# One-core state-space and attention block: attention's first tile before the last pass's tail, gates summed by a scan

**Trace summary.** The page is one execution under the profiler, slowest core; times in us unless marked ns, Lnnn a source line. Parts: engine busy times, 40 slices in busy tenths (PEclk is TensorE's granted clock), DMA queues, the critical chain, the costliest instruction groups (busy, mean ns, idle before and its releaser), DMA issues. The chain is left out here.

```text
span 710.2 us, 10738 instructions
## 1 busy us (share of the span) xinstructions
PE 552.3 (78%) x3436; PEld 434.6 (61%) x3436; DVE 562.9 (79%) x840; ACT 482.0 (68%) x925; POOL 495.1 (70%) x483
## 2 busy tenths in 40 slices
PE   5866988977796898789689876578866777988953
PEld 3335656766665777776567665467743566777842
DVE  3066999996998898799499879989932498999950
ACT  2349879997979699797879979879812324543321
POOL 1013898798998779889487989969942746777212
PEclk9877999999999998999899999999985999999875
DMA  5041423213432131344212143424110100100000
GB/s 166 10 142 41 149 93 104 83 60 105 136 108 98 52 100 65 105 129 129 66 63 87 60 130 116 128 69 115 35 31 15 30 15 16 31 16 16 30 16 30
DMA packets 43867, 53.11 MB, mean 75 GB/s; under 512 B 5346, under 2 KB 22948, under 8 KB 43812
## 3 DMA queue, kind: packets, MB, share of 16 engines
q1 hardware_dynamic: 42676, 52.41, 24.2%
q10 hardware_dynamic: 1136, 0.02, 0.1%
HBM read 47.70 MB, written 2.62 MB: 71 GB/s over the span
## 5 line engine op out<-in xcount | busy, mean ns | idle before, releaser
L441 POOL TENSOR_TENSOR hC<-h,c_all 128x512 f32<-128x512 f32 x256 | 340.7, 1351 | 73.2 <-DVE h L901 27.6
L1254 PE MATMUL p_y<-ident,hC 128*128 128x128 f32 x1024 | 162.5, 286 | 22.9 <-POOL hC L441 18.0
L616 ACT ACTIVATE dA<-delta,a_neg 128x512 f32<-128x512 f32 x256 | 168.4, 712 | 9.0 <-DVE h L901 8.8
L901 DVE TENSOR_TENSOR_SCAN h<-dA,p_tr 128x512 f32<-128x512 f32 x128 | 149.5, 1200 | 24.9 <-ACT dA L616 11.7
L607 ACT ACTIVATE duB<-duT,b_tok 128x256 f32<-128x256 f32 x384 | 162.8, 497 | 0.7 <-issue 0.4
L901 DVE TENSOR_TENSOR_SCAN h<-dA,h_last,p_tr 128x512 f32<-128x512 f32 x128 | 156.0, 1258 | 7.2 <-POOL hC L441 3.9
L1254 PEld LDWEIGHTS p_y<-ident,hC 128*128 128x128 f32 x1024 | 125.6, 147 | 50.7 <-POOL hC L441 35.8
L1243 PE MATMUL p_tr<-ident,duB 128*128 128x128 f32 x768 | 124.5, 290 | 37.8 <-ACT duB L607 27.9
L1243 PEld LDWEIGHTS p_tr<-ident,duB 128*128 128x128 f32 x768 | 94.7, 149 | 75.8 <-ACT duB L607 41.2
L1160 PE MATMUL p_a<-xnT,w_conv 128*128 128x512 f32 x128 | 63.5, 596 | 1.4 <-ACT yg L565 1.4
L844 DVE TENSOR_TENSOR p_tr<-z_exp,b_all 128x512 f32<-128x512 f32 x64 | 59.2, 926 | 0.0
(11 more groups left out here) (152 smaller groups left out, 857.7 us busy)
## 6 DMA issues: line engine op xcount, KB each, us to landing
c_all<-bc_scratch SPq DMA_DIRECT2D x128, 256.0 KB, 3.2
b_all<-bc_scratch SPq DMA_DIRECT2D x32, 256.0 KB, 3.6
x_in<-in_L_attn_a_x_dram SPq DMA_DIRECT2D x4, 512.0 KB, 5.0
x_res<-in_L_attn_a_x_dram SPq DMA_DIRECT2D x8, 256.0 KB, 4.2
xa<-xs SPq DMA_DIRECT2D x8, 256.0 KB, 2.7
out_dram<-ob SPq DMA_DIRECT2D x8, 256.0 KB, 2.3
h<-in_L_attn_a_conv_w_dram SPq DMA_DIRECT2D x1, 512.0 KB, 6.8
bc_scratch<-xdbl SPq DMA_DIRECT2D x4, 128.0 KB, 3.0
```

The source lines that it names most:

```text
L441: pool.tensor_tensor(hC[:, k, :], h[:, k, :], c_all[:, q % NC, :], ALU.mult).then_inc(s_hC, 1)
L616: nc.scalar.activation(dA[:, q % NQ, dt, :], delta[:, first:first + HALF], ACT.Exp, scale=a_neg[:, dt * NS + i:dt * NS + i + 1]).then_inc( ...
L901: nc.vector.tensor_tensor_scan(h[:, k, :], dA[:, q % NQ, dt, :], p_tr[:, k, :], h_last[:, v - HU:v - HU + 1] if half else 0.0, ALU.mult, A ...
L1254: last = nc.tensor.matmul(p_yT[:, at:at + P], hC[:, k, t * P:(t + 1) * P], ident[:, :], is_transpose=True, start=(v % HU == 0 and t % 2 == ...
```

**Old kernel.**

- median of 3 runs: 711.91 us (708.93 to 712.52)
- the profiled execution's own time: 712.14 us
- its span: 710.2 us
- DVE busy: 562.9 us, 79%
- PE busy: 552.3 us, 78%
- POOL busy: 495.1 us, 70%
- ACT busy: 482.0 us, 68%
- mean granted TensorE clock: 0.908

**Computes.**

```python
def mamba(x, W_in, conv_w, conv_b, W_x, W_dt, b_dt, A_log, D, W_out):
    xs, res = jnp.split(x @ W_in, 2, axis=-1)
    xc = causal_depthwise_conv(xs, conv_w) + conv_b
    u = _silu(xc)
    dt, Bm, Cm = jnp.split(u @ W_x, [DT_RANK, DT_RANK + D_STATE], axis=-1)
    delta = jax.nn.softplus(dt @ W_dt + b_dt)
    A = -jnp.exp(A_log)
    def step(h, inp):
        d_t, B_t, C_t, u_t = inp
        h = jnp.exp(d_t[:, :, None] * A) * h + d_t[:, :, None] * B_t[:, None, :] * u_t[:, :, None]
        return (h, jnp.einsum('bdn,bn->bd', h, C_t))
    _, ys = lax.scan(step, h0, (delta, Bm, Cm, u))
    return ((ys + u * D) * _silu(res)) @ W_out

def _cope(query, attn_logits, pos_emb):
    gates = jax.nn.sigmoid(attn_logits)
    pos = jnp.cumsum(gates[..., ::-1], axis=-1)[..., ::-1]
    ...
    return logits_ceil * w + logits_floor * (1.0 - w)

x = x + mamba(_layernorm(x))
x = x + tanh(_layernorm(x) @ weight @ aux_weight1 @ aux_weight2 + bias)
x = x + attention_with_cope(_layernorm(x))   # softmax(logits + _cope) @ v, then @ Wo + bo
x = x + tanh(_layernorm(x) @ weight @ aux_weight1 @ aux_weight2 + bias)
```

**Patch.** The last pass gets a table of its own (AT_END), which puts row 3's half 0 output, second norm, feed-forward and the sum into xs inside the pass, and the bias row of the output projection too. Attention's tile 0 is normalised, turned, projected and multiplied around half 1's gating and output; half 1's second norm and feed-forward stand inside attention's step 0. VectorE takes the last hC product, and tile 0's products of q and k, from GpSimd. The gates of one tile are laid out row, head, reversed position, and are summed by one scan over 256 elements, with a factor of 0 at the start of each group of four. In all passes the turns of du for the second half stand behind xs1 instead of xs3, in one duT buffer instead of two, and the turn of half 0's second norm stands in the next pass (behind unit 5) instead of behind unit 59. Some SBUF tiles are declared in another order (not shown).

```diff
+            if b == NB - 1:
+                return ["yt2", "yt3", "hT0", "duT2", "duT3", "out1", "ffn0", "bo", "yt0", "yt1", "hT1", "out0", "ffn1"]
             if b == NB:
-                return ["ffn0", "yt2", "yt3", "out1", "hT1", "ffn1"]
+                return ["hT0", "ffn0", "yt2", "yt3", "out1", "hT1", "ffn1"]
             return ((["xnT0", "xnT1"] if prep else []) + (["yt2", "yt3"] if carry else [])
-                    + (["xs0", "xs1", "xs2", "xs3"] if prep else []) + ["duT2", "duT3"] + (["out1", "ffn0"] if carry else [])
+                    + (["hT0"] if carry else []) + (["xs0", "xs1"] if prep else []) + ["duT2", "duT3"] + (["xs2", "xs3"] if prep else [])
+                    + (["out1", "ffn0"] if carry else [])
                     + (["xdbl0", "xdbl1", "bt0", "bt1", "z0", "z1", "z2", "z3"] if prep else [])
                     + ["yt0", "yt1"] + (["hT1"] if carry else []) + ["out0"] + (["ffn1"] if carry else [])
-                    + (["gate0", "gate1", "gate2", "gate3", "duT0", "duT1"] if prep else []) + ["hT0"])
+                    + (["gate0", "gate1", "gate2", "gate3", "duT0", "duT1"] if prep else []))
...
-        AT = {"xnT0": 1, "xnT1": 2, "yt2": 3, "yt3": 4, "xs0": (5, 6, 7, 8), "xs1": (9, 10, 11, 12), "xs2": (13, 14, 15, 16),
-              "xs3": (17, 18, 19, 20), "duT2": 21, "duT3": 22, "out1": (23, 24, 25, 26), "ffn0": (25, 27), "xdbl0": (28, 29), "xdbl1": (30, 31),
+        AT = {"xnT0": 1, "xnT1": 2, "yt2": 3, "yt3": 4, "xs0": (5, 6, 7, 8), "xs1": (9, 10, 11, 12), "duT2": 13, "duT3": 14,
+              "xs2": (15, 16, 17, 18), "xs3": (19, 20, 21, 22), "hT0": 5, "out1": (23, 24, 25, 26), "ffn0": (25, 27), "xdbl0": (28, 29), "xdbl1": (30, 31),
               "bt0": 32, "bt1": 34, "z0": 35, "z1": 36, "z2": 38, "z3": 39, "yt0": 41, "yt1": 42, "hT1": 43, "out0": (44, 45, 46, 47),
-              "ffn1": (49, 50), "gate0": 51, "gate1": 52, "gate2": 53, "gate3": 54, "duT0": 55, "duT1": 56, "hT0": 59,
+              "ffn1": (49, 50), "gate0": 51, "gate1": 52, "gate2": 53, "gate3": 54, "duT0": 55, "duT1": 56,
               "skip0": (24, 26), "skip1": (40, 48),
 
               "yg1": 2, "ln1": (10, 13), "norm1": (19, 21), "x1_1": 29, "ln2_1": 30, "yg0": HU + 1, "xdbl_out": (34, 35), "norm2_1": 37,
               "z_out": (39, 40, 42, 43), "zmin": 43, "delta": (50, 51), "x1_0": 51, "ln2_0": 52, "norm2_0": 57,
 
               "rstd1": 15, "rstd2_1": 32, "x2_0": 33, "du": (51, 52), "rstd2_0": 54, "x2_1": 56}
+        AT_END = {**AT, "bo": 29, "yt0": 35, "yt1": 36, "hT1": 39, "out0": (40, 41, 42, 43), "ffn1": (44, 45), "skip1": (46, 48),
+                  "x1_0": 45, "ln2_0": 45, "rstd2_0": 46, "norm2_0": 49, "x2_1": 51, "hT0_end": 49, "ffn0_end": (51, 52), "x2_0_end": 56}
+        TIMES = [AT] * (NB - 1) + [AT_END]
...
                     pool.wait_ge(s_sum, b * NU + v - 3 + SUM0)
-                    pool.tensor_tensor(hC[:, k, :], h[:, k, :], c_all[:, q % NC, :], ALU.mult).then_inc(s_hC, 1)
+                    if prep or v < NU - 1:
+                        pool.tensor_tensor(hC[:, k, :], h[:, k, :], c_all[:, q % NC, :], ALU.mult).then_inc(s_hC, 1)
...
+                    if not prep and v == AT["x2_0_end"]:
+                        add_ffn(b, 0)
 
             rstd1(0)
             rstd1(1)
             for b in range(NB):
                 pool_turn(b)
-            add_ffn(NB - 1, 0)
-            rstd2(NB - 1, 1)
-            add_ffn(NB - 1, 1)
...
                     attn_rstd(1, j - 1, first=(j == 1))
+                else:
+                    add_ffn(NB - 1, 1)
 
             attn_rstd(0, 0, first=True)
             attn_rstd(0, 1)
-            products(0)
+            rstd2(NB - 1, 1)
             attn_rstd(0, 2)
             products(1)
-            pool.wait_ge(c_bo, 2)
+            wait_emptied(pool, NB - 1, "bo")
             for j in range(TT):
                 pool_step(j)
...
             def duT_out(turn, k):
-                first = side(turn if k >= 2 else turn + 1, TT * DI) + 2 * k * DI
+                first = 2 * k * DI
                 take_out(turn, f"duT{k}", duT[:, first:first + 2 * DI], ACT.Copy)
...
                         col = side(b, TT * NS) + (half * TPH + t) * NS + i
-                        first = side(b, TT * DI) + (half * TPH + t) * DI
+                        first = (half * TPH + t) * DI
                         last = nc.scalar.activation(duB[:, q % NQ, t, :], duT[:, first:first + DI], ACT.Copy, scale=b_tok[:, col:col + 1])
...
+                        if due("hT0"):
+                            hT_out(b, 0)
                     if prep:
                         for k in range(4):
                             if due(f"xs{k}"):
                                 xs_out(b, k)
+                    for k in range(2, 4):
+                        if due(f"duT{k}"):
+                            duT_out(b, k)
                     if due("xs3"):
                         if prep:
                             silu_u(b)
                         silu_gate(b)
-                    for k in range(2, 4):
-                        if due(f"duT{k}"):
-                            duT_out(b, k)
                     if carry and due("ffn0"):
                         ffn_out_half(b, 0)
+                    if not prep and due("bo"):
+                        bank = bank_of(b, "bo")
+                        wait_full(act, b, "bo")
+                        nc.scalar.activation(bo_all[:, :], p_a[:, bank, 0:DM], ACT.Copy).then_inc(s_empty[bank], 1)
...
-                    if due("hT0"):
-                        hT_out(b, 0)
-
+                    else:
+                        if due("hT0_end"):
+                            hT_out(NB, 0)
+                        if due("ffn0_end"):
+                            ffn_out_half(NB, 0)
...
-            ffn_out_half(NB, 0)
-            for k in range(2, 4):
-                yt_out(NB, k)
-            hT_out(NB, 1)
-            ffn_out_half(NB, 1)
-
...
                 act.wait_ge(c_L, j + 1)
-                nc.scalar.activation(g[:, :, :, :].rearrange("p s t h -> p (s t h)"), p_tr[:, 0, 0:NB * NB * NH], ACT.Tanh,
-                                     scale=0.5).then_inc(c_th, 1)
+                nc.scalar.activation(g[:, :, :, :].rearrange("p s h r -> p s r h"),
+                                     p_tr[:, 0, 0:NB * NB * NH].rearrange("p (s r h) -> p s r h", r=NB, h=NH), ACT.Tanh, scale=0.5).then_inc(c_th, 1)
...
                 exps(j)
+                if j == 0:
+                    hT_out(NB, 1)
+                    ffn_out_half(NB, 1)
...
+            yt_out(NB, 2)
             normalise3(0)
+            yt_out(NB, 3)
             turned(c_t1, xT3[:, 0, :], c_e1, 0)
+            qk_out(0)
             normalise3(1)
-            qk_out(0)
+            base_out(0)
+            gates(0)
             turned(c_t1, xT3[:, 1, :], c_e1, 1)
             qk_out(1)
-            base_out(0)
-            gates(0)
             normalise3(2)
             for j in range(TT):
...
-                    wait_full(dve, b - 1 + c, f"hT{c}")
+                    wait_full(dve, b, f"hT{c}")
...
+            nc.vector.memset(restart[:, :, 0:1], 0.0)
+            nc.vector.memset(restart[:, :, 1:NB], 1.0)
...
-            gate_y(NB - 1, 1)
-            add_out(NB - 1, 1)
-            ln2_stats(NB - 1, 1)
-            ln2_norm(NB - 1, 1)
-
-            NSTEP = 12
+            NSTEP = 10
...
-                gf = g[:, :, :, :].rearrange("p s t h -> p (s t h)")
-                lf = lg[:, :, :, :].rearrange("p s t h -> p (s t h)")
+                gf = g[:, :, :, :].rearrange("p s h r -> p (s h r)")
+                lf = lg[:, :, :, :].rearrange("p s h r -> p (s h r)")
                 dve.wait_ge(c_th, j + 1)
-                link(nc.vector.tensor_scalar(g[:, :, NB - 1, :], g[:, :, NB - 1, :], 1.0, None, ALU.add))
-                for t in range(NB - 2, -1, -1):
-                    link(nc.vector.scalar_tensor_tensor(g[:, :, t, :], g[:, :, t, :], 1.0, g[:, :, t + 1, :], ALU.add, ALU.add))
+                link(nc.vector.tensor_scalar(gf, gf, 1.0, None, ALU.add))
+                link(nc.vector.tensor_tensor_scan(pos[:, :], restart[:, :, :].rearrange("p a r -> p (a r)"), gf, 0.0, ALU.mult, ALU.add))
                 for m in range(NB):
-                    last = nc.vector.tensor_scalar(cl[:, m, :], gf, float(2 * m), float(2 * m + 2), ALU.max, ALU.min)
+                    last = nc.vector.tensor_scalar(cl[:, m, :], pos[:, :], float(2 * m), float(2 * m + 2), ALU.max, ALU.min)
                 link(last)
                 dve.wait_ge(c_base, j + 1)
-                steps = p_tr[:, 3, NB * NH:NB * PW].rearrange("p (a h) -> p a h", h=NH)
-                nc.vector.tensor_tensor(lg[:, :, :, :], p_tr[:, 0, 0:NB * NB * NH].rearrange("p (s t h) -> p s t h", t=NB, h=NH),
-                                        base[:, :, :].unsqueeze(2).to_broadcast([P, NB, NB, NH]), ALU.add).then_inc(c_lgp, 1)
```

(143 more changed lines are left out.)

1 line of the change is left out of this document (removed).

**Predicted.** The prediction took VectorE to set attention's step period of 14.6 to 17 us, with PE the next limit. It summed 712 - 19 - 7 - 4 = 682 us, 80% range 669 to 694.

**After the run.** Change in run time: -4.6%.

| | before | after |
|---|---|---|
| median | 710.85 us (708.93 to 712.52, 4 runs) | 677.72 us (676.57 to 678.82, 4 runs) |
| span of the profiled execution | 710.2 us | 676.4 us |
| DVE busy | 562.9 us | 563.3 us |
| PE busy | 552.3 us | 543.6 us |
| POOL busy | 495.1 us | 496.3 us |

The kernel is faster: the ratio to the kernel before is 0.9535 with a 95% interval of 0.9502 to 0.9567. VectorE, ScalarE and GpSimd are as busy as before, within 1.2 us, and PE is busy 8.7 us less while its granted clock is higher; so most of what went away is idle time.

What follows compares the result with a forecast made beforehand.

Steps and rivals of the forecast that it cites:

- Starting attention ahead of the tail: Between recurrence and attention: tile 0 goes before half 1's tail, gates start some 22 us earlier, less 3 us: 19 us gained.
- tile 0's own chain: From the last scan, near 518, to attention's gates: statistics through tanh take about 19 us, so gates start near 537.
- The products, forecast at 2.8 us on VectorE: Tile 0's products before attention's gates: about 2.8 us on VectorE instead of 4.94 on GpSimd.
- The scan in the steps: In attention's steps: one scan plus one add replaces the first add and three dependent sums, counted as 7 us gained.
- the new pair: Scan of about 0.65 us plus one add in attention's steps: about 11 us over eight tiles instead of about 22.
- the next limit: In attention's steps: PE, needing some 13.7 us a step, limits next, so the gain counts as 7 us.
- Turning du earlier: In the passes: removes PE's 14.3 us of waits, but the Silu block still withholds the decays: 4 us gained.
- The strongest way to a slower kernel: New positions block in-order queues, 8 us in each of four passes, and step 0 stalls: about 720 us; slower 0.02.

**Why the prediction of 682 us held, and which of its terms did not.**

**The main cause.** The kernel went from 710.85 to 677.72 us, and two moves make most of it. First, attention's tile 0 no longer waits for half 1's output, second norm and feed-forward: with that order alone put back the kernel took 692.91 us, 15.2 us more. Second, the turns of du stand ahead of ScalarE's Silu block: with that alone put back it took 693.61 us, 15.9 us more (13.5 by the ratios to the kernel before). The turn of the second norm adds about 4 us (682.06 us with it put back, not clear of the noise), and the scan nothing that can be measured (677.22 us with the old sums). Together that is 33.0 to 36.1 us, against 33.1 measured. The forecast of a faster kernel, 682 us in a range of 669 to 694, held; but two of its three terms were off, in opposite directions, and it is luck that one made up for the other: 19 + 7 + 4 = 30 us were forecast, and the stretches of the trace give 18.1 + 0.9 + 14.8 = 33.8.

**Starting attention ahead of the tail, forecast at 19 us: right, with 18.1.** The forecast added up tile 0's own chain to about 19 us from the last scan and took the gates to start 22 us earlier; it charged 3 us for the feed-forward inside step 0. Measured, the stretch from the last gating to the gates shrank from 37.7 to 16.8 us, 20.9 us, and step 0 grew from 16.0 to 18.8, which leaves 18.1. Tile 0's chain from the end of the last scan (502.86) to the gates (523.92) took 21.1 us. In step 0 PE spent 4.1 us on half 1's norm turn and feed-forward ahead of tile 1's scores. With the old order put back the stretch was 36.5 us and step 0 14.8. The products, forecast at 2.8 us on VectorE, took 2.50. TensorE's granted clock was low in this stretch on both sides, 0.73 before and 0.79 after, and what that costs shows in a kernel that differs from this one only behind the stretch (GpSimd's products of tiles 2 to 7 cut down): in its traced execution the clock there was 1.00, and the stretch took 13.9 us instead of 16.8.

**The scan in the steps, forecast at 7 us: this term failed.** The forecast saw that the three dependent sums took 3.68 us beside GpSimd's products and 0.74 us without, and counted the new pair, a scan of about 0.65 us and one add, at 11 us over eight tiles instead of 22, that is, nearly without such stretching. Steps 1 to 7 took 106.4 us before and 105.5 after, and with the old sums put back the time was the same, 677.22 against 677.72 us. The step that failed is that stretching beside GpSimd, once taken from the sums, would be gained: the scan is stretched too, and the operations behind it are stretched more. It also took PE for the next limit, at 13.7 us a step; in steps 1 to 7 PE was busy 88.6 us before, 12.7 a step (the 13.7 held the end of the kernel too), so the traces do not show PE as what stopped the gain. VectorE's busy time by group in steps 1 to 7, before:

```profile
L1060 DVE SCALAR_TENSOR_TENSOR g<-g 128x64 f32<-128x64 f32 x21 | 12.5, 597 | 0.7
...
L1062 DVE TENSOR_SCALAR cl<-g 128x256 f32<-128x256 f32 x28 | 6.4, 288 | 0.2
...
L1058 DVE TENSOR_SCALAR g<-g 128x64 f32<-128x64 f32 x7 | 4.2, 606 | 0.0
...
L1072 DVE TENSOR_TENSOR cl<-cl 128x256 f32<-128x256 f32 x7 | 3.9, 561 | 0.2
...
L1091 DVE TENSOR_TENSOR at<-lg,rc 128x256 f32<-128x256 f32 x7 | 3.5, 500 | 0.2
```

and after:

```profile
L1069 DVE TENSOR_TENSOR_SCAN pos<-restart,g 128x256 f32<-128x256 f32 x7 | 9.9, 1415 | 0.2
...
L1071 DVE TENSOR_SCALAR cl<-pos 128x256 f32<-128x256 f32 x28 | 8.1, 350 | 0.2
...
L1080 DVE TENSOR_TENSOR cl<-cl 128x256 f32<-128x256 f32 x7 | 5.8, 833 | 0.2
...
L1099 DVE TENSOR_TENSOR at<-lg,rc 128x256 f32<-128x256 f32 x7 | 5.2, 744 | 0.2
L1068 DVE TENSOR_SCALAR g<-g 128x256 f32<-128x256 f32 x7 | 4.1, 587 | 3.3 <-ACT g L748 3.3
```

The first add and the sums fell from 16.7 to 14.0 us, 2.7 less. The caps (+1.7), the second sum of caps (+1.9) and the weights (+1.7) took 5.3 more, the reductions and others took less, and in all VectorE was busy 96.6 us instead of 98.5. Of these 1.9 us its idle time before the second reduction, waiting for ScalarE's exponentials, took 1.6 back (3.9 us instead of 2.3). (The 3.3 us of idle time in the last row stand before tile 1's first operation and belong to step 0.) The scan itself took 0.69 us only where GpSimd had no operation of 128x512 at work, 1.64 to 1.80 where it had one, and 1.42 on average, where the forecast had 0.65 for it. In all 40 records of this scan in five kernels it was one or the other. With GpSimd's products cut to a thirty-second for tiles 2 to 7, scan and adds again stood level, 674.02 and 674.63 us: GpSimd's additions then fell beside the scan, and it took 1.55 us on average. The Trainium skill, GPSIMD Engine Reference, § 8. Key points, says that GpSimd shares its SBUF interfaces with VectorE and contends with instructions that have two SBUF inputs or run in a two-port mode. The traces agree: the gates' scan reads both inputs from SBUF and took 0.69 to 1.80 us, while the recurrence's scans, one input of which lies in PSUM, took 1.19 to 1.22 us before and after (128 of them; the other 128, which also start from a carried state, 1.24 to 1.28), beside a GpSimd that was busy 103.9 of 125 us in a pass before the change.

**Turning du earlier, forecast at 4 us: this term was too small by a factor of three to four.** The forecast read PE's 14.3 us of waiting for the copies of turned du and then held back 10 of them, because the Silu block would still keep the decays from the scans. That step failed. Scans had stopped because PE's queue stood: the output projection waited for its bank, the sums of states waited behind it, and so GpSimd and VectorE stood 6.50 and 5.60 us in pass 2. The projection that came late then held VectorE again at its addition, 4.11 us there and 10.9 in three passes. After the change the Silu block is as long, and at the same place VectorE stood 1.75 us, since decays already made carry the scans over it. The scans still waited 12.3 us for decays in the passes (11.7 before), but none of it beside a Silu block, which stand at 109, 220, 332 and 442 us: 8.3 us fall between 63 and 70 us, 1.0 at 174 and 3.0 at 403. With the turns put back the kernel took 13.5 to 15.9 us more, PE waited 13.7 us again in three places, and VectorE's 5.6 us (5.61) and its wait for the projection (14.4 us against 4.2 after) came back. So the wait in the row was worth all of itself.

**What the forecast left out.** The passes also shortened by 5.6 us over their borders (3.1, 2.2 and 0.3), where the second norm's turn no longer stands; put back alone, it made those stretches 4.9 us longer, and the scans' wait for PE's turned products of du and B rose from 1.8 to 8.0 us. Against that the last half pass grew by 3.4 us, from 45.9 to 49.2, with half 0's tail inside it (48.4 to 49.2 us in every kernel that keeps the tail there; the tail was not taken out alone), and the part up to the first gating by 2.3 us. That part starts at 120.0 us before, and at 120.4 to 122.3 in the kernels with one thing put back and the one after, so at least some of the 2.3 is scatter; its cause was not tested.

**The strongest way to a slower kernel** was that new positions would block the in-order queues in every pass. They did the opposite: one blocked queue was freed.

**What to carry to other kernels.**

Where an in-order queue waits for a copy that stands behind a long block on another engine, look at what waits behind it in the queue: here a wait of PE of 13.7 us was worth 13.5 to 15.9 us, because the sums of the main loop stood behind it, and because another engine's queue held an operation that needed its result. A wait for a neighbour engine that sits in one operation need not be gained by making that operation shorter or single while the neighbour's work stays: here the next operations took it over. A tail that needs little of each engine is best put behind the first steps of the next stage, and its price is read in the step that takes it in (here 2.8 us for 20.9).

**What the runs showed of the hardware.**

The gates' scan of 128x256, with both inputs in SBUF, took 0.69 us without a large operation of GpSimd, 1.64 beside its products and up to 1.80 us beside its additions, which were stretched too (1.65 us where the same addition took 1.27 beside the old sums); the recurrence's scans of twice the width, with one input in PSUM, stayed at 1.19 to 1.22 us. Taking away most of GpSimd's product work, from 25.5 to 4.2 us in steps 1 to 7, made the whole kernel only 3.7 us shorter, which is not clear of the noise. With the granted clock at 1.00 instead of 0.79 the stretch between the last gating and the gates took 13.9 us instead of 16.8.
